# Attention scores from three bf16 parts of q and k, split straight from PSUM into two sets of buffers

**Trace summary.** The page is one execution under the profiler, slowest core; times in us unless marked ns, Lnnn a source line. Parts: engine busy times, 40 slices in busy tenths (PEclk is TensorE's granted clock), DMA queues, the critical chain, the costliest instruction groups (busy, mean ns, idle before and its releaser), DMA issues.

```text
span 767.3 us, 17197 instructions
## 1 busy us (share of the span) xinstructions
PE 699.8 (91%) x5608; PEld 507.3 (66%) x5640; DVE 562.5 (73%) x1013; ACT 566.3 (74%) x804; POOL 555.6 (72%) x284
## 2 busy tenths in 40 slices
PE   2769589999999999999999999999999998499997
PEld 1434366666766666666666666666666667479997
DVE  6886488878788887878888787888878778752331
ACT  2545188888888888888888888888888876793450
POOL 6071049899898889899888899789898947664370
PEclk9989799999999999999999999999999999799999
DMA  9966579999989999998999988999998960000101
GB/s 283 372 244 208 198 266 310 275 296 275 290 266 254 314 285 285 269 284 270 269 285 305 285 271 279 271 286 262 298 293 280 273 193 2 0 1 15 43 0 55
DMA packets 61722, 176.73 MB, mean 230 GB/s; under 512 B 7808, under 2 KB 18560, under 8 KB 61696
## 3 DMA queue, kind: packets, MB, share of 16 engines
q1 hardware_dynamic: 59584, 169.05, 70.9%
q10 hardware_dynamic: 1152, 4.19, 1.5%
q0 software_dynamic: 960, 3.15, 1.1%
HBM read 161.69 MB, written 14.68 MB: 230 GB/s over the span
## 4 chain that ended last, share of the span: by engine, by line
PE 74%; DVE 5%; ACT 3%; issue 2%; DVEq 0%; ACTq 0%
PE banks L721 27%; PE banks L704 17%; PE banks L733 16%; PE banks L1120 6%; PE banks L1105 5%; DVE big L630 2%; PE banks L701 1%; ACT ctx_all L903 1%; PE banks L534 1%; ACT unsplit L914 1%; DVE shift L996 1%; ACT hT_hi L914 1%; ACT ring L654 0%; ACT w_hi L919 0%; PE banks L559 0%
## 5 line engine op out<-in xcount | busy, mean ns | idle before, releaser
L594 POOL TENSOR_TENSOR ring<-ring,neg_mask 128x1024 f32<-128x1024 f32 x224 | 475.1, 2159 | 130.5 <-DMA ring<-in_bias 104.6
L614 DVE CUSTOM_DVE_ANT_0 ring<-banks,ring 128x1024 f32<-128x1024 f32 x256 | 312.4, 1221 | 90.5 <-issue 63.3
L654 ACT ACTIVATE ring<-ring,neg_max 128x1024 f32<-128x1024 f32 x256 | 294.8, 1152 | 47.8 <-DVE neg_max L614 41.3
L721 PE MATMUL banks<-ident,ring 128*128 128x128 f32 x2048 | 277.7, 276 | 10.1 <-DVE big L630 7.5
L721 PEld LDWEIGHTS banks<-ident,ring 128*128 128x128 f32 x2048 | 229.9, 141 | 73.6 <-issue 38.4
L675 ACT ACTIVATE big<-banks 128x512 f32<-128x512 f32 x320 | 182.0, 589 | 39.9 <-PE banks L721 39.8
L704 PE MATMUL banks<-k_st,q_st 128*128 128x512 f32 x512 | 188.9, 450 | 9.4 <-ACT big L339 5.9
L733 PE MATMUL banks<-big,v_st 128*32 128x256 f32 x2048 | 136.4, 385 | 0.0
L630 DVE COPY big<-banks 128x512 f32<-128x512 f32 x192 | 131.7, 686 | 3.2 <-PE banks L721 3.2
L704 PEld LDWEIGHTS banks<-k_st,q_st 128*128 128x128 f32 x512 | 80.4, 192 | 52.9 <-DVE neg_max L614 24.3
L733 PEld LDWEIGHTS banks<-big,v_st 128*32 128x32 f32 x2048 | 53.7, 109 | 43.5 <-issue 21.0
(11 more groups left out here) (117 smaller groups left out, 542.7 us busy)
## 6 DMA issues: line engine op xcount, KB each, us to landing
ring<-in_bias SPq DMA_DIRECT2D x248, 512.0 KB, 5.3
q_st<-q_parts SPq DMA_DIRECT2D x64, 128.0 KB, 5.0
k_st<-k_parts SPq DMA_DIRECT2D x64, 128.0 KB, 5.6
k_parts<-big SPq DMA_DIRECT2D x24, 256.0 KB
ring<-in_bias ACTq DMA_DIRECT2D x8, 512.0 KB, 15.6
q_parts<-big SPq DMA_DIRECT2D x16, 256.0 KB
ctx_all<-in_x SPq DMA_DIRECT2D x2, 1024.0 KB, 9.7
big<-in_mask SPq DMA_DIRECT2D x2, 1024.0 KB, 19.9
```

The source lines that it names most:

```text
L594: pool.tensor_tensor(ring[:, t, :], ring[:, t, :], neg_mask[:, bass.ds(u // H, 1), t, :].rearrange("p o k -> p (o k)"), ALU.add).then_inc( ...
L614: nc.vector.tensor_tensor_reduce(out=ring[:, t, :], in0=banks[:, s:s + 2, :].rearrange("p b n -> p (b n)"), in1=ring[:, t, :], scale=-1.0, ...
L654: act.activation(ring[:, t, :], ring[:, t, :], ACT.Exp, scale=-1.0, bias=neg_max[:, parity, t:t + 1]).then_inc(probs_ready, 1)
L721: last = nc.tensor.transpose(banks[:, pt_bank(half, t), k * P:(k + 1) * P], ring[:, t, kt * P:(kt + 1) * P], ident[:, :])
```

**Timings so far.**

| what | value |
| --- | --- |
| time, median of 3 runs | 770.43 us (769.72 to 771.43) |
| the profiled execution: time, span of its trace | 769.09 us, 767.3 us |
| busy share: TensorE matmuls, VectorE, ScalarE, GpSimd | 91%, 73%, 74%, 72% |
| busy share of TensorE, window 200 to 400 us | 195.5 of 200 us |
| DMA share of the core's 16 DMA engines, same window | 0.92, at 280 GB/s |
| scores matmul (L704), 512 of 128x512, mean of one | 450 ns |
| its weight load, and that of the bf16 mask matmul (L701) | 192 ns, 97 ns |
| ScalarE in the first stage: copy to xT (L322), eviction (L339), mask conversion (L329) | two of a group 1.07 us; 0.69 us; 1.05 us |
| v projection of a group (L227), 16 matmuls at full clock | 3.62 us |

**Task.**

```python
x = _ln(src) * (1.0 + scale) + shift          # scale, shift from the timestep
q = (x @ Wq + bq).reshape(B, S, N_HEAD, HEAD_DIM).transpose(0, 2, 1, 3)
k = (x @ Wk + bk).reshape(B, S, N_HEAD, HEAD_DIM).transpose(0, 2, 1, 3)
v = (x @ Wv + bv).reshape(B, S, N_HEAD, HEAD_DIM).transpose(0, 2, 1, 3)
scores = jnp.einsum('bhqd,bhkd->bhqk', q / math.sqrt(HEAD_DIM), k) + attention_bias
scores = jnp.where(src_mask, -jnp.inf, scores)
probs = jax.nn.softmax(scores, axis=-1)
ctx = jnp.einsum('bhqk,bhkd->bhqd', probs, v)
x = x + (ctx @ Wo + bo)
h = _ln(x) * g2 + beta2
return x + _gelu2(h @ W1 + b1) @ W2 + b2
```

**Modification.** q and k are now split into three bf16 parts, whose sum is the float32 value. The score is one matmul of bf16 stacks with all 128 rows used: eight slots of 16 rows, each the product of one part of q with one part of k, as the slot tables give. ScalarE writes the first part straight from PSUM with the bias, VectorE forms the residue from PSUM, ScalarE rounds the residue to the second part, and the third is formed by VectorE for the first batch and by GpSimd for the second. The scale of q is put into the weights once. The parts of even and odd groups lie in different buffers. GpSimd no longer zeroes the stacks, and starts masking only after the last normalised x. In the third stage the transposed context lies in `gated_0_hi`. The diff, cut to its core:

```diff
-STORED = (2, 3)
+PARTS = 3
+Q_STACK = ((0, 0, 3), (3, 0, 3), (6, 0, 2))
+K_STACK = ((0, 0, 2), (2, 0, 2), (4, 0, 3), (7, 2, 3))
+STACK_LOADS = 16 * (len(Q_STACK) + len(K_STACK))
+RESIDUES = 4
...
-    q_parts = nc.dram_tensor("q_parts", (U, 2, HD, S), F32, kind="Internal").ap()
-
-    k_parts = nc.dram_tensor("k_parts", (U, 3, HD, S), F32, kind="Internal").ap()
+    q_parts = nc.dram_tensor("q_parts", (U, PARTS, HD, S), BF16, kind="Internal").ap()
+
+    k_parts = nc.dram_tensor("k_parts", (U, PARTS, HD, S), BF16, kind="Internal").ap()
...
-        q_st = sb("q_st", [P, 2, S], F32R)
-        k_st = sb("k_st", [P, 2, S], F32R)
+        q_st = sb("q_st", [P, 2, S], BF16)
+        k_st = sb("k_st", [P, 2, S], BF16)
...
+        odd_parts = early_sb("odd_parts", [P, QK, PARTS, GN], BF16)
...
-        qk_parts = [carve(2, GN, dt=F32R) for _ in range(QK)]
+        qk_parts = [carve(QK, PARTS, GN, dt=BF16), odd_parts]
...
-        qk_f32 = [carve(GN) for _ in range(2)]
+        residue = [carve(GN) for _ in range(RESIDUES)]
...
-            for r in range(2):
-                rows = slice(2 * HD * r, 2 * HD * (r + 1))
-                for src, dst in ((q_parts[u, :, :, :], q_st), (k_parts[u, r:r + 2, :, :], k_st)):
-                    sp.dma_start(dst[rows, parity, :].bitcast(F32), src.rearrange("a d s -> (a d) s"))\
+            for src, dst, stack in ((q_parts, q_st, Q_STACK), (k_parts, k_st, K_STACK)):
+                for slot, first, end in stack:
+                    rows = slice(slot * HD, (slot + end - first) * HD)
+                    sp.dma_start(dst[rows, parity, :], src[u, first:end, :, :].rearrange("a d s -> (a d) s"))\
                       .then_inc(stacks_in[parity], 16)
 
-        def stored_parts(n, groups):
-
-            return 16 * STORED[n // DC] * (1 + groups)
+        def stored_parts(groups):
+
+            return 16 * PARTS * groups
+
+        def b_qk(n):
+
+            return (b_qs, b_k)[n // DC][:, n % DC:n % DC + 1]
...
-                    for n in range(QK):
-                        sp.wait_ge(parts_saved[n], stored_parts(n, NG))
-                    sp.wait_ge(fixed_ready, 1)
+                    for s in range(2):
+                        for n in range(QK):
+                            sp.wait_ge(parts_saved[s][n], stored_parts(NG // 2))
                     load_stacks(sp, 0, 0)
                     load_stacks(sp, 1, 1)
                 for n in range(QK):
 
-                    sp.wait_ge(qk_split, 2 + QK * k + n + 1)
+                    sp.wait_ge(part3_ready[b], QK * g + n + 1)
                     dst = (q_parts, k_parts)[n // DC]
                     first_head = b * H + (n % DC) * (H // DC)
-                    for part in range(STORED[n // DC]):
+                    for part in range(PARTS):
                         sp.dma_start(dst[first_head:first_head + H // DC, part, :, g * GN:(g + 1) * GN],
-                                     qk_parts[n][:, part % 2, :].bitcast(F32))\
-                          .then_inc(parts_saved[n], 16)
+                                     qk_parts[k % 2][:, n, part, :]).then_inc(parts_saved[k % 2][n], 16)
...
-            pool.memset(q_st[:, :, :].bitcast(F32), 0.0)
-            pool.memset(k_st[:, :, :].bitcast(F32), 0.0)
...
+            act.wait_ge(w_in, 16 * 3)
+            act.activation(w_q, w_q, ACT.Copy, scale=HD ** -0.5).then_inc(w_q_scaled, 1)
...
+            def second_part(k, n):
+
+                m = QK * k + n
+                act.wait_ge(residue_ready, 2 + m + 1)
+                act.activation(qk_parts[k % 2][:, n, 1, :], residue[m % RESIDUES], ACT.Copy)\
+                   .then_inc(part2_ready, 1)
...
-                    act.wait_ge(qk_split, QK * k + n + 1)
-                    act.activation(qk_f32[n % 2], banks[:, 2 + n % 2, :], ACT.Identity,
-                                   bias=(b_qs, b_k)[n // DC][:, n % DC:n % DC + 1],
-                                   scale=(HD ** -0.5, 1.0)[n // DC]).then_inc(qk_copied, 1)
+                    if k >= 2:
+                        act.wait_ge(parts_saved[k % 2][n], stored_parts(k // 2))
+                    act.activation(qk_parts[k % 2][:, n, 0, :], banks[:, 2 + n % 2, :], ACT.Identity,
+                                   bias=b_qk(n)).then_inc(part1_ready, 1)
+                    if n > 0:
+                        second_part(k, n - 1)
...
+                second_part(k, QK - 1)
...
+            def third_part(k, n):
+
+                m = QK * k + n
+                dve.wait_ge(part2_ready, m + 1)
+                nc.vector.tensor_tensor(qk_parts[k % 2][:, n, 2, :], residue[m % RESIDUES],
+                                        qk_parts[k % 2][:, n, 1, :], ALU.subtract).then_inc(part3_ready[0], 1)
...
-                    dve.wait_ge(qk_copied, 2 + QK * k + n + 1)
-
-                    dve.wait_ge(parts_saved[n], stored_parts(n, k))
-                    hi, lo = (qk_parts[n][:, i, :] for i in range(2))
-                    step(nc.vector.tensor_copy(hi, qk_f32[n % 2]))
-                    nc.vector.tensor_tensor(lo, qk_f32[n % 2], hi.bitcast(F32), ALU.subtract)\
-                      .then_inc(qk_split, 1)
+                    m = QK * k + n
+                    dve.wait_ge(part1_ready, m + 1)
+                    if m >= RESIDUES:
+                        b_free, n_free = divmod(m - RESIDUES, QK * NG)
+                        dve.wait_ge(part3_ready[b_free], n_free + 1)
+                    nc.vector.scalar_tensor_tensor(residue[m % RESIDUES], banks[:, 2 + n % 2, :], b_qk(n),
+                                                   qk_parts[k % 2][:, n, 0, :], ALU.add, ALU.subtract)\
+                      .then_inc(residue_ready, 1)
+                    if b == 0 and n > 0:
+                        third_part(k, n - 1)
                 if k + 1 < B * NG:
                     save_v(dve, k)
+                if b == 0:
+                    third_part(k, QK - 1)
...
+            pe.wait_ge(w_q_scaled, 1)
...
-                    pe.wait_ge(qk_copied, QK * k + n + 1)
+                    pe.wait_ge(residue_ready, QK * k + n + 1)
...
+            pool.wait_ge(x1_ready, B * NG)
             pool.wait_ge(mask_done, T)
-            head_pairs(pool, 0, H, head)
+            for m in range(QK * NG, QK * NG * B):
+                k, n = divmod(m, QK)
+                pool.wait_ge(part2_ready, m + 1)
+                pool.tensor_tensor(qk_parts[k % 2][:, n, 2, :], residue[m % RESIDUES],
+                                   qk_parts[k % 2][:, n, 1, :], ALU.subtract).then_inc(part3_ready[1], 1)
+                if m - QK * NG < len(POOL_MASKED):
+                    mask(0, POOL_MASKED[m - QK * NG])
+            head(1, 1)
+            head_pairs(pool, 2, H, head)
...
-                    pe.wait_ge(stacks_in[parity], 64 * (u // 2) + 64)
+                    pe.wait_ge(stacks_in[parity], STACK_LOADS * (u // 2) + STACK_LOADS)
...
-        ctxT_hi = q_st[:, :, :].rearrange("p a (c n) -> p (a c) n", n=GN)
-        ctxT_lo = k_st[:, :, :].rearrange("p a (c n) -> p (a c) n", n=GN)
+        ctxT_hi, ctxT_lo = gated_0_hi[:, 0:NG * DC, :], gated_0_hi[:, NG * DC:2 * NG * DC, :]
```

More of the change, by code:

```diff
@@ L133, in carve @@
         def carve(*shape, dt=F32):
-            n = int(np.prod(shape)) // (4 if dt == U8 else 1)
+            n = int(np.prod(shape)) // {U8: 4, BF16: 2}.get(dt, 1)
             flat = big_words[:, taken[0]:taken[0] + n]
@@ L181, in layer_kernel @@
         xT_ready, xT_saved = sem("xT_ready"), sem("xT_saved")
-        qk_ready, qk_copied, qk_split = sem("qk_ready"), sem("qk_copied"), sem("qk_split")
-        parts_saved = [sem(f"parts_saved{i}") for i in range(QK)]
+        qk_ready, w_q_scaled = sem("qk_ready"), sem("w_q_scaled")
+        part1_ready, residue_ready, part2_ready = sem("part1_ready"), sem("residue_ready"), sem("part2_ready")
+        part3_ready = [sem(f"part3_ready{b}") for b in range(B)]
+        parts_saved = [[sem(f"parts_saved{s}_{n}") for n in range(QK)] for s in range(2)]
         v_ready, v_saved, b_qs_ready = sem("v_ready"), sem("v_saved"), sem("b_qs_ready")
@@ L360, in step @@
                 dve.wait_ge(dve_step, steps[0])
-            dve.sem_inc(qk_split, 2)
+            dve.sem_inc(residue_ready, 2)
             dve.sem_inc(v_saved, 2)
             dve.sem_inc(shifted, LEAD)
-            for n in range(QK):
-                dve.sem_inc(parts_saved[n], stored_parts(n, 0))
             dve.wait_ge(early_in, 16 * len(early_loads))
@@ L459, in _ @@
             pe.sem_inc(xT_saved, DC)
-            pe.sem_inc(qk_copied, 2)
             pe.wait_ge(silu_ready, 1)
@@ L580, in head @@
                         load_stacks(sp, u + 1, 1 - parity)
-            for n in range(QK):
-                sp.wait_ge(parts_saved[n], stored_parts(n, NG * B))
+            for s in range(2):
+                for n in range(QK):
+                    sp.wait_ge(parts_saved[s][n], stored_parts(NG * B // 2))
             head(1, 1)
@@ L590, in _, with mask @@
         def _(pool):
+            def mask(u, t):
```

(26 more changed lines are left out.)

**Predicted.** The prediction took TensorE's matmuls to bound the loop, and ScalarE's work per group the projections ahead of it, with the tail unchanged: 770.4 - 12 (first stage) - 6 (loop) = 752 us, range 741 to 763.

**Effect.** The edit saved 3.4% of the run time.

| what | before | after |
| --- | --- | --- |
| time, median of 4 runs | 770.18 us (769.72 to 771.43) | 744.51 us (744.07 to 744.85) |
| ratio, 95% interval | 1 | 0.9664 (0.9647 to 0.9681) |
| span of the profiled execution | 767.3 us | 742.6 us |
| bytes of parts stored in the first stage | 40 x 256 KB = 10.5 MB | 48 x 128 KB = 6.3 MB |
| first bias load of head 1 issued at | 102.50 us | 88.19 us |

The kernel is 25.7 us faster. The spans of the two profiled executions differ by 24.7 us, and divide like this: 14.4 us came off ahead of the first values matmul (114.91 - 100.54), 10.2 us between it and the last one of the loop (516.7 against 506.5 us), and 0.1 us in the tail.

The account below looks back on a forecast made before the run.

Parts of the forecast that it names:

- the likeliest case: Whole kernel: 752 us predicted, range 741 to 763; faster by over 0.2% given 0.93.
- the loop: Loop over the 32 heads: TensorE sets the time; cheaper scores pairs save 0.2 us x 32 = 6 us.
- the first stage: Ahead of the loop: the last v projection ends at 78 instead of 90.6 us, 12 us off.
- VectorE's drag beside GpSimd's masking makes the first stage long: Projections ahead of the loop: VectorE's split operations take 2.34 and 2.50 us beside masking; ScalarE waits 5.40 us for them.
- two sets of buffers take the store waits away: Ahead of the loop: VectorE waits 7.18 us for stores of its parts; the change has two sets of buffers.
- ScalarE's work sets 14 us a group, and the last v projection ends at 78 us in place of 90.6: Ahead of the loop, from 24.7: three groups of 14, the last of 8, v of 3.6; 12 us off.
- the low clock of the last v projection is part of the loss: End of the projections: the last v projection is six us long at a low clock after idling; 3.6 expected.
- the scores save 6 us in the loop by a shorter weight load, since fp32r needs no more passes than bf16: Scores pair: weight load 192 to 97 ns; 0.07 to 0.1 us at three places a head, 0.03 at five.
- more and smaller pieces of the stacks hold up the bias tiles, up to 1 us a head: Loop's load queue: 7 or 8 stack issues ahead of bias tiles cost 32 us, giving 784 us; slower given 0.05.

**Why the prediction was right, and where its reasons were not.**

The measured 744.51 us lies in the range of 741 to 763, 7.5 us below the likeliest case. Two causes were named, the loop and the first stage, and both are there. The loop's was sized too small; the first stage's came out near the forecast, 14.4 us against 12, but by luck, since it was attributed to the wrong work.

**The main cause.** The larger share, 14.4 us, came off ahead of the loop, and its main source is the number of bytes of split q and k that the first stage stores: 10.5 MB before, 6.3 MB after. Before, the stores of the second batch stand one behind the other in SyncE's queue, 20 of 256 KB in 24.1 us, 1.2 us each, and the DMA engines moved 204 GB/s from 85 to 100 us; after, a store of 128 KB holds the queue for 0.6 us. The same queue issues head 1's bias loads behind the last store's landing: at 102.50 us before, at 88.19 us after, and the first values matmul follows 12.4 us later in both. The experiment that shows it: in the kernel before with bf16 scores, with the old split, buffers and masking, halving the bytes of each store brought the first values matmul from 119.9 to 106.7 us and the time from 766.7 to 752.5 us. Storing each part twice in the changed kernel took it from 744.5 to 778.2 us, slower than before, though that doubled the number of stores as well as the bytes. In the changed kernel the stores are no longer what binds: there the chain up to the last store is GpSimd's.

**Step: VectorE's drag beside GpSimd's masking makes the first stage long.** Wrong. The drag was real: a cast of 0.43 us took 2.34 us, a subtraction of 0.69 us 2.50 us. The Trainium skill, "SBUF — State Buffer", section "SBUF: two separate sides", says that VectorE and GpSimd share a pair of SBUF ports that one instruction holds alone; these rows agree, and the residue formed from PSUM takes 0.75 us also beside GpSimd's masks (69 to 76 us). But it was not what made the stage long: the kernel with halved stores gained its 14.2 us with the drag in place, 2.3 to 2.5 us an operation. Starting the masking later, alone, left the time at 771.6 against 771.1 us. That moved the drag from the second group to the third; in the second VectorE then waited 2.2 and 2.7 us at a time for stores, and SyncE 8.1 us in place of 3.6 for them to land. What a first stage without any drag would gain on the old stores was not tried. The step that failed is the reading of the waits: 5.4 us of ScalarE behind VectorE and 7.2 us of VectorE behind the stores were put side by side as drags of the projections, though the last one showed which queue stayed full.

**Step: two sets of buffers take the store waits away.** Right, and small. With one set again the changed kernel took 749.1 us, 4.3 us more by the ratios. Two sets let the engines run ahead of the queue, but do not drain it.

**Step: ScalarE's work sets 14 us a group, and the last v projection ends at 78 us in place of 90.6.** Nearly right as a forecast: groups start at 25.00, 39.15, 53.80 and 67.17 us, 13.4 to 14.7 us apart, and the v projection ends at 79.9 us. (The sum gave the third group six mask conversions; it has four, 2.1 us less.) The gap of 10.7 us is not what the kernel gained, though. The sum ended at TensorE's last projection, and the path to head 1 goes through the last store. The term measured 14.4 us against 12. It is also not limited by ScalarE alone: the chain of after from 60 to 84 us is GpSimd's, eight third parts (1.1 us) with seven masks (2.1 us) between them.

**Step: the low clock of the last v projection is part of the loss.** The clock was low, 0.62 from 85 to 100 us before and 1.00 after. But before, head 1 waits for its bias meanwhile: with late masking alone the clock was 0.81 in that stretch, and nothing was gained. It counts once the stores no longer bind: with halved stores the last v projection, 5.91 us in place of 3.62 at full clock, lay on the chain.

**Step: the scores save 6 us in the loop by a shorter weight load, since fp32r needs no more passes than bf16.** The mechanism is right and the size too small, 10.2 us; with fp32r scores put back alone the kernel took 757.1 us and its loop 11.6 us more. The weight load fell from 192 to 98 ns. The pair fell by 0.13 us after the values (estimated 0.07 to 0.1) and by 0.04 us elsewhere (estimated 0.03). Over a head that is 0.55 us, of which 0.21 us came back as longer transposes and a gap before them, in part behind ScalarE's exponential (a wait seen eight times in 200 us and not before), while a stop at VectorE's maximum and copy gave 0.05 us. The net is 0.38 us in this head (16.86 to 16.48). The Trainium skill, "TensorE: Matmul & The Clock Gate", section "Weight-path perf modes — Fast Weight Load (FWL) and DoubleRow", says that weights of 128 columns that are not fp32 load about twice as fast; 192 against 98 ns agrees, though the transposes' float32 weights take only 140 ns.

**Step, for the other side: more and smaller pieces of the stacks hold up the bias tiles, up to 1 us a head.** It did not happen in the loop: GpSimd's waits for the bias went from 24.9 to 22.0 us in 200 us. The price exists, but once: with bf16 scores alone, on the old stores, the sixteen stack loads of the first two heads held the queue for 7.3 us in place of 3.6 for eight, in front of the stores of batch 1. The first values matmul came 5.0 us late, which took back more than half of the loop's 8.6 us.

**How the parts add.** They do not add singly. From before, bf16 scores alone give 4.4 us; from after, fp32r scores cost 12.6 us. The first kernel's store queue is full, so issues put into it cost time; the second one's has room. The first values matmul came 5.0 us later with the bf16 stacks, 13.1 us earlier with the halved stores on top, and a further 6.2 us earlier in the changed kernel. Between the kernel of 752.5 us (old split, one set, early masks, 5.2 MB of stores) and after (new split, two sets, late masks, 6.3 MB) there are 8 us (7 by the ratios). About 4 of them are what two sets gave in the changed kernel; how the rest divides among the split from PSUM, the start of the masking and the gap between 508.1 and 506.5 us in the loop was not tried.

**What to carry to other kernels.**

Where work is handed over through DRAM, count the bytes of the stores against what one queue moved in the profile (here some 204 GB/s), and look for what is issued behind them and must wait for their landing: the start of the next stage is read there, not at the last matmul. Time that an engine wins in front of a full queue is no gain yet: here it came back as a wait for the stores. When a queue's instructions grow longer, compare the shortest with the median: 0.59 against 1.2 us told here that the queue was full, and not that a store is slow to issue. A change that narrows a type for the sake of the matmul may earn most of its time in the stores of that type.

**What the runs showed of the hardware.**

- Stores of 128 rows of 2 KB (256 KB) hold SyncE's queue for 1.18 to 1.2 us in the median and for 0.59 us at the least, those of 1 KB for 0.57 to 0.61 us. From 85 to 100 us of before the DMA engines moved 204 GB/s at a busy share of 0.53. Bias loads in after reached 350 GB/s at a share of 1.00 (95 to 110 us). Why the stores stop at half was not tried.
- A pair of fp32r matmuls of 512 columns adds 0.47 us to the chain where its weight load is hidden, a pair of bf16 matmuls 0.43 us. The first had data in 64 of the 128 rows, the second in all; the two were not varied apart.
- After the values matmuls (32 columns wide) the next weight load shows in the chain: 0.19 to 0.20 us with fp32r weights (0.66 or 0.67 against 0.47), 0.11 us with bf16 (0.54 against 0.43), close to the 192 and 98 ns of the loads themselves.
